# A decoder layer: late weights in two buffers and another order of the engines in the feed-forward stage

## What was changed

The late weights (wl_f) get a second buffer, and their sums are made two groups ahead. The buffer for the second reading of W2 shrinks from eight to four slots, since the second buffer takes the room. The lists of GpSimd, ScalarE, VectorE and TensorE are put in another order; the late chunk's sum is written to hid rather than to late.

```diff
-        wl_f = at("wl_f", 148768, [P, 8, 2, P])
+        wl_f = [at("wl_f0", 148768, [P, 8, 2, P]), at("wl_f1", 214304, [P, 8, 2, P])]
...
-        w2_again = at("w2_again", 206112, [P, 8, D])
+        w2_again = at("w2_again", 206112, [P, 4, D])
...
             def late_weights(g):
-                if g:
-                    sp.wait_ge(f["wlhi"], f0["wlhi"] + g)
-                    sp.wait_ge(f["wllo"], f0["wllo"] + g)
+                if g >= 2:
+                    sp.wait_ge(f["wlhi"], f0["wlhi"] + g - 1)
+                    sp.wait_ge(f["wllo"], f0["wllo"] + g - 1)
...
             def again(n):
-                if n >= 8:
-                    sp.wait_ge(f["ahi"], f0["ahi"] + n - 7)
+                if n >= 4:
+                    sp.wait_ge(f["ahi"], f0["ahi"] + n - 3)
...
             late_sums(0)
-            late_lo(0)
+            late_sums(1)
+            pool.wait_ge(s_b, 16)
...
             early_lo(3)
             second_lo(2)
+            early_lo(4)
+            late_lo(0)
             second_lo(3)
-            early_lo(4)
-            pool.wait_ge(s_b, 16)
+            pool.wait_ge(L[3, "xn"], B)
             for n in range(NG):
-                if n + 1 < NG:
-                    late_sums(n + 1)
-                    late_lo(n + 1)
                 if n + 4 < NG:
                     second_lo(HALF_S[n + 4])
                 if n + 5 < NG:
                     early_lo(n + 5)
+                if n + 1 < NG:
+                    late_lo(n + 1)
+                if n + 2 < NG:
+                    late_sums(n + 2)
                 second_lo(LATE_S[n])
-                if n == 0:
-                    pool.wait_ge(L[3, "xn"], B)
-                g.tensor_tensor(xacc[:, n, :], xacc[:, n, :], b2_sb[:, :], ALU.add).then_inc(s_xb, 1)
+                if n < 4:
+                    bias(2 * n)
+                    bias(2 * n + 1)
...
             p1_copy(0)
+            early_hi(3)
             p1_copy(1)
             act.wait_ge(s_b1, 16 * NF)
-            hidden_early(0)
-            early_hi(3)
             x_second(4)
             x_second(5)
+            hidden_early(0)
             hidden_early(1)
-            p1_copy(2)
+            early_hi(4)
             x_second(6)
             x_second(7)
...
             for g in range(NG):
-                if g + 1 < NG:
-                    late_hi(g + 1)
                 if g + 4 < NG:
                     second_hi(HALF_S[g + 4])
                     p1_copy(g + 4)
+                if g + 1 < NG:
+                    late_hi(g + 1)
+                if g + 1 == NG:
+                    second_hi(LATE_S[g])
+                    hidden_late(g)
                 hidden_second(g, "c22", "g22", 2 * g + 1, late[:, 2])
...
+            for b in range(4):
+                last = v.bn_stats(stats[:, 4 + b, :], xacc[:, 4 + b, :])
+                x_first_lo(b)
+            link(last)
+            layernorm(3, xn3, 1)
...
-                v.tensor_tensor(late[:, 0], p4_bank(g), late[:, 0], ALU.add).then_inc(f["c21"], 1)
+                v.tensor_tensor(hid[:, LATE_S[g] % 2], p4_bank(g), late[:, 0], ALU.add).then_inc(f["c21"], 1)
...
             u2(NG - 1)
             u3(NG - 1)
+            c21(NG - 1)
             u4(NG - 1)
             c22(NG - 1)
-            c21(NG - 1)
+            h_lo(LATE_S[NG - 1])
             c12(NG - 1)
-            h_lo(LATE_S[NG - 1])
...
+            def first_products():
+                pe.wait_ge(c["y"], LAST1)
+                pe.wait_ge(f["welo"], f0["welo"] + 1)
+                pe.wait_ge(L[3, "hi"], 4)
+                pe.wait_ge(f["xf"], f0["xf"] + 4)
+                for k in range(2):
+                    for ch in range(2):
+                        t.matmul(E_bank[k], we_hi[:, 0, 2 * k + ch, :], xB_hi[:, k, ch, :], start=ch == 0, stop=False)
+                        t.matmul(E_bank[k], we_lo[:, 0, 2 * k + ch, :], xB_hi[:, k, ch, :], start=False, stop=False)
+                pe.wait_ge(L[3, "lo"], 4)
...
             for g in range(4, NG - 1):
                 p5(g)
-                y0(LATE_S[g - 1], FIRST)
                 p7(g)
                 p6(g + 1)
+                y0(LATE_S[g - 1], FIRST)
                 p3(g)
                 y0(LATE_S[g - 1], LAST)
                 p4(g)
             p7(NG - 1)
+            p5(NG - 1)
+            p4(NG - 1)
             y0(LATE_S[NG - 2], FIRST)
-            p4(NG - 1)
-            p5(NG - 1)
             p3(NG - 1)
             y0(LATE_S[NG - 2], LAST)
             y0(NF - 1, EVERY)
```

More of the change, by code:

```diff
@@ L193, in decoder_layer @@
         s_weraw = [sem(f"weraw_in{i}") for i in range(2)]
-        s_wlraw = sem("wlraw_in")
+        s_wlraw = [sem(f"wlraw_in{i}") for i in range(2)]
         s_w2raw = [sem(f"w2raw_in{i}") for i in range(2)]
@@ L365, in late_weights @@
             def late_weights(g):
-                if g:
-                    sp.wait_ge(f["wlhi"], f0["wlhi"] + g)
-                    sp.wait_ge(f["wllo"], f0["wllo"] + g)
-                sp.dma_start(wl_f[:, 0:4].rearrange("p (a s) c n -> p a (s c) n", a=2),
-                             w1[2 * g:2 * g + 2].rearrange("a p c n -> p a c n")).then_inc(s_wlraw, 16)
+                if g >= 2:
+                    sp.wait_ge(f["wlhi"], f0["wlhi"] + g - 1)
+                    sp.wait_ge(f["wllo"], f0["wllo"] + g - 1)
+                sp.dma_start(wl_f[g % 2][:, 0:4].rearrange("p (a s) c n -> p a (s c) n", a=2),
+                             w1[2 * g:2 * g + 2].rearrange("a p c n -> p a c n")).then_inc(s_wlraw[g % 2], 16)
             def again(n):
-                if n >= 8:
-                    sp.wait_ge(f["ahi"], f0["ahi"] + n - 7)
-                    if (n - 8) % 3 == 2:
-                        sp.wait_ge(f["alo2"], f0["alo2"] + (n - 8) // 3 + 1)
-                    else:
-                        sp.wait_ge(f["alo"], f0["alo"] + n - 8 - (n - 8) // 3 + 1)
-                sp.dma_start(w2_again[:, n % 8], w2[n]).then_inc(s_x[n % 8], 16)
+                if n >= 4:
+                    sp.wait_ge(f["ahi"], f0["ahi"] + n - 3)
+                    if (n - 4) % 3 == 2:
+                        sp.wait_ge(f["alo2"], f0["alo2"] + (n - 4) // 3 + 1)
+                    else:
+                        sp.wait_ge(f["alo"], f0["alo"] + n - 4 - (n - 4) // 3 + 1)
+                sp.dma_start(w2_again[:, n % 4], w2[n]).then_inc(s_x[n % 4], 16)
             early(0)
@@ L389, in _ @@
             late_weights(0)
+            late_weights(1)
             sp.dma_start(b2_sb[:, :], b2.partition_broadcast(P)).then_inc(s_b, 16)
@@ L396, in _ @@
             for g in range(NG):
-                if g + 1 < NG:
-                    late_weights(g + 1)
+                if g + 2 < NG:
+                    late_weights(g + 2)
                 if g + 5 < NG:
                     early(g + 5)
-                if g < 2:
-                    for n in range(4 * g, 4 * g + 4):
+                if g == 0:
+                    for n in range(4):
                         again(n)
@@ L406, in _ @@
                         second(s_)
-            for n in range(8, NF):
+            for n in range(4, NF):
                 again(n)
@@ L533, in late_sums @@
             def late_sums(n):
[L535 to L540, removed]
+                w = wl_f[n % 2]
+                pool.wait_ge(s_wlraw[n % 2], 16 * (n // 2 + 1))
+                if n >= 2:
+                    pool.wait_ge(f["wlhi"], f0["wlhi"] + n - 1)
+                    pool.wait_ge(f["wllo"], f0["wllo"] + n - 1)
+                g.tensor_tensor(w[:, 4], w[:, 2], w[:, 3], ALU.add).then_inc(f["S0"], 1)
+                g.tensor_tensor(w[:, 6], w[:, 0], w[:, 2], ALU.subtract)
                 pool.wait_ge(f["S0"], f0["S0"] + 2 * n + 1)
-                g.tensor_tensor(wl_f[:, 5], wl_f[:, 4], wl_f[:, 0], ALU.subtract).then_inc(f["S0"], 1)
+                g.tensor_tensor(w[:, 5], w[:, 4], w[:, 0], ALU.subtract).then_inc(f["S0"], 1)
                 pool.wait_ge(f["S0"], f0["S0"] + 2 * n + 2)
-                g.tensor_tensor(wl_f[:, 7], wl_f[:, 1], wl_f[:, 5], ALU.subtract).then_inc(f["S"], 1)
+                g.tensor_tensor(w[:, 7], w[:, 1], w[:, 5], ALU.subtract).then_inc(f["S"], 1)
             def late_lo(n):
                 pool.wait_ge(f["wlhi"], f0["wlhi"] + n + 1)
-                g.tensor_tensor(wl_lo[:, n % 2], wl_f[:, 3:8], wl_hi[:, n % 2], ALU.subtract).then_inc(f["wllo"], 1)
+                g.tensor_tensor(wl_lo[:, n % 2], wl_f[n % 2][:, 3:8], wl_hi[:, n % 2], ALU.subtract).then_inc(f["wllo"], 1)
             early_lo(0)
@@ L556, in _, with bias @@
             late_sums(0)
-            late_lo(0)
+            late_sums(1)
+            pool.wait_ge(s_b, 16)
+            def bias(b):
+                g.tensor_tensor(xacc[:, b, :], xacc[:, b, :], b2_sb[:, :], ALU.add).then_inc(s_xb, 1)
             early_lo(3)
             second_lo(2)
+            early_lo(4)
+            late_lo(0)
             second_lo(3)
-            early_lo(4)
-            pool.wait_ge(s_b, 16)
```

(100 more changed lines are left out.)

## The program it belongs to

```
x = x + self_attention(layernorm(x)) ; x = x + cross_attention(layernorm(x))
h = gelu_tanh(layernorm(x) @ W1 + b1)          # 1024 x 512 @ 512 x 2048
x = x + (nan_to_num(h @ W2) + b2)              # 1024 x 2048 @ 2048 x 512
```

## The kernel as it stood

| | us |
|---|---|
| median of 3 runs | 2148.42 (2142.91 to 2149.89) |
| the profiled execution | 2142.97, span 2141.2 |
| TensorE busy in the span | 2046.0 (96%) |
| VectorE, ScalarE, GpSimd busy | 1460.0, 1042.8, 579.4 |
| last chain, by engine | PE 84%, DVE 8%, issue 4%, ACT 3%, POOL 2% |

### Profiler output for the unedited kernel

How to read it: one execution, slowest core, us unless ns; L and a number is a source line. 1 busy time by engine, 2 the same in 40 slices (tenths; PEclk the granted TensorE clock), 3 DMA queues, 4 the chain that set the end, 5 groups by cost and what they waited for, 6 DMA issues and landing times.

```text
span 2141.2 us, 33014 instructions
## 1 busy us (share of the span) xinstructions
PE 2046.0 (96%) x11304; PEld 1754.7 (82%) x11304; DVE 1460.0 (68%) x2320; ACT 1042.8 (49%) x2268; POOL 579.4 (27%) x456
## 2 busy tenths in 40 slices
PE   4999999999999999999899999999999999978979
PEld 3888888888888888887688888888888888866757
DVE  6777777777777777777666666666666666675436
ACT  3555555555555555555544444444444444445432
POOL 2122122222222122222122222222222222324641
PEclk9999999999999999999999999999999999988999
DMA  7000000000000000011111111111111111022112
GB/s 232 15 21 16 15 20 20 20 10 20 20 20 15 15 20 20 15 45 40 46 42 43 42 42 42 42 42 42 42 42 42 42 42 42 7 60 89 60 35 79
DMA packets 47496, 83.26 MB, mean 39 GB/s; under 512 B 7634, under 2 KB 13906, under 8 KB 46930
## 3 DMA queue, kind: packets, MB, share of 16 engines
q1 hardware_dynamic: 47442, 82.54, 12.3%
HBM read 80.42 MB, written 2.10 MB: 39 GB/s over the span
## 4 chain that ended last, share of the span: by engine, by line
PE 84%; DVE 8%; issue 4%; ACT 3%; POOL 2%; DMA 0%; SPq 0%; DVEq 0%; ACTq 0%; POOLq 0%
PE bank L1397 21%; PE bank L1399 20%; PE bank L1398 20%; PE bank L1457 9%; PE bank L1502 6%; PE bank L1570 1%; PE bank L1571 1%; PE bank L1653 1%; PE bank L1652 1%; PE bank L1627 1%; DVE negmax L1065 1%; DVE V_lo L1059 1%; DVE stats L963 1%; POOL wl_lo L548 1%; DVE pT_lo L1103 1%
## 5 line engine op out<-in xcount | busy, mean ns | idle before, releaser
L1075 DVE SCALAR_TENSOR_TENSOR xacc<-bank,rinv,xacc 128x512 f32<-128x512 f32 x512 | 376.1, 746 | 71.1 <-PE bank L1399 71.0
L585 ACT ACTIVATE pT_hi<-bank 128x512 fp32r<-128x512 f32 x320 | 190.8, 597 | 202.3 <-PE bank L1502 202.0
L1065 DVE TENSOR_REDUCE negmax<-bank 128x1 f32<-128x640 f32 x256 | 210.3, 822 | 36.8 <-PE bank L1457 29.7
L639 ACT ACTIVATE prob<-bank,negmax 128x640 f32<-128x640 f32 x256 | 202.7, 792 | 66.7 <-DVE negmax L1065 66.7
L1103 DVE TENSOR_TENSOR pT_lo<-bank,pT_hi 128x512 fp32r<-128x512 f32 x320 | 218.1, 682 | 2.4 <-ACT pT_hi L585 2.4
L1502 PE MATMUL bank<-ident,prob 128*128 128x128 f32 x1280 | 191.3, 272 | 0.0
L1502 PEld LDWEIGHTS bank<-ident,prob 128*128 128x128 f32 x1280 | 159.3, 140 | 18.7
L455 POOL TENSOR_TENSOR wo_lo<-wo_raw,wo_hi 128x512 fp32r<-128x512 f32 x32 | 41.3, 1292 | 428.3 <-ACT wo_hi L585 428.3
L1397 PE MATMUL bank<-xwv_hi,cT_hi 128*128 128x256 f32 x512 | 144.1, 281 | 3.2 <-DVE xV_lo L1123 3.2
L725 ACT ACTIVATE xprob<-xscore,negmax 128x128 f32<-128x128 f32 x256 | 99.5, 391 | 95.5 <-DVE negmax L1156 95.5
L1398 PE MATMUL bank<-xwv_lo,cT_hi 128*128 128x256 f32 x512 | 144.0, 281 | 0.0
(11 more groups left out here) (224 smaller groups left out, 5911.6 us busy)
## 6 DMA issues: line engine op xcount, KB each, us to landing
wq_raw<-in_wq SPq DMA_DIRECT2D x32, 256.0 KB, 2.7
wo_raw<-in_wo SPq DMA_DIRECT2D x32, 256.0 KB, 2.7
xwv_raw<-in_xwv SPq DMA_DIRECT2D x16, 512.0 KB, 3.4
xwk_raw<-in_xwk SPq DMA_DIRECT2D x32, 256.0 KB, 3.6
xwq_raw<-in_xwq SPq DMA_DIRECT2D x32, 256.0 KB, 3.4
xwo_raw<-in_xwo SPq DMA_DIRECT2D x32, 256.0 KB, 2.7
w_raw<-in_w SPq DMA_DIRECT2D x16, 256.0 KB, 3.1
wl_f<-in_w SPq DMA_DIRECT2D x8, 512.0 KB, 3.6
```

The costliest lines, as they stand in the source:

```text
L585: return s.activation(dst, src, ACT.Copy)
L639: s.activation(prob[:, slot, i, :].rearrange("p (a t) -> p a t", a=2), S_bank[i % 2], ACT.Exp, bias=negmax[:, slot, i:i + 1], scale=1.0, a ...
L1065: v.tensor_reduce(negmax[:, slot, i:i + 1], S_bank[i % 2], mybir.AxisListType.XY, ALU.max, negate=True).then_inc(a["max"], 1)
L1075: v.scalar_tensor_tensor(xacc[:, 4 * half + i, :], M, rinv[:, k, i:i + 1], xacc[:, 4 * half + i, :], ALU.mult, ALU.add).then_inc(sems["y"], 1)
```

## Measured

New time over old: 1.0052, so slower.

| | before | after |
|---|---|---|
| median | 2146.61 us (2142.91 to 2149.89, 9 runs) | 2156.55 us (2154.09 to 2160.64, 9 runs) |
| ratio to before | | 1.0052, 95% interval 1.0038 to 1.0065 |
| span of the profiled execution | 2141.2 us | 2152.8 us |
| TensorE busy in it | 2046.0 us (96%) | 2053.4 us (95%) |

A forecast was written before the change was run, and what follows sets the result against it. The prediction took the feed-forward stage's tensor engine to be bound by what other engines hand it, at both ends. Terms -21 - 6 + 9.6 + 4 = -13.4 us took 2148.42 to 2135 us, 8 times in 10 between 2122 and 2147.

The forecast's parts named there:

- Late groups: Late groups of the feed-forward stage: sums two groups ahead free wl_lo from GpSimd's line and shorten waits, 21 us gained.
- Groups 0 to 2: GpSimd's line early_lo, late_lo, late_sums, second_lo ends 3.2 us too late for TensorE in each group, 9.6 us lost.
- bad case: GpSimd stalls groups 0 to 2 by 5 us or more each, clock falls, ring costs 10 us: near 2156; slower 0.09.
- likeliest case: Whole kernel: the terms sum to -13.4 us, giving 2135 us; chance of faster 0.74.
- Early part: Before the first late product: the 6.2 us wait on we_lo goes, VectorE's chain remains, 6 us gained.
- The end: Second reading of the weights: four slots instead of eight make VectorE and GpSimd wait for loads, 4 us lost.

## Looking back

### Why the prediction was wrong

The forecast was 2135 us; the kernel took 2156.55 us, 0.5% more than before. The main cause is an order of GpSimd's jobs in groups 0 to 2: the low half of the weights that TensorE needs next (second_lo, which writes w_lo) stands behind early_lo, late_lo and late_sums. With second_lo moved ahead of late_sums, and nothing else, the kernel took 2144.1 us, 12.5 us less, and was no longer slower than before (ratio 0.9988). A second fault of order, in TensorE's list of the late groups, cost nearly as much: with that one put right alone the kernel took 12.0 us less.

The forecast changed the time by -13.4 us, the span grew by 11.6 us. Of these 25 us the late groups hold 10.6, the early part 5.9 and the slow clock in group 0 behind it 2.3, GpSimd's line in groups 0 to 2 4.5 and the end 1.5.

- **Late groups: the step that failed.** The forecast said that with the sums two groups ahead wl_lo no longer hangs on GpSimd's line, and took off 21 us: 7.4 us of waits on wl_lo, 8.4 us of waits on hidden_lo and 5 us of low clock. 10.4 us came. The waits on hidden_lo went from this stretch, and the matmuls took 2.9 us less; but the waits on wl_lo were 8.2 us instead of nothing. The line was indeed gone. In the kernel before, ScalarE had to wait 3.09 us for the sums before it could make wl_hi, and 9.5 us passed from p4 to the product that needs wl_lo (p6); after the change it was 6.3 us. What was left had not been looked up: wl_hi has two slots, so wl_hi, and wl_lo after it, must wait for p4 of two groups before, and ScalarE finishes that group's hidden chunk first, as the traces show. The change also moved the first half of y0 from ahead of p6 to behind it, so that only 2.8 us of other products stood between p4 and p6. With all of y0 and p3 moved ahead of p6 the waits went, the stretch fell from 56.05 to 43.45 us, and the kernel took 2144.6 us. That is 23 us under the 66.48 us of before, close to what was forecast for the change itself.
- **Groups 0 to 2: right mechanism, mis-sized.** The forecast added GpSimd's jobs to 8.9 us and took three waits of 3.2 us, 9.6 us in all. The waits were there, 2.98 to 3.00 us each; but the forecast gave no working for its 3.2 us, so that its closeness is in part luck. The term left out what follows a wait: TensorE ran at 1.2 GHz for some 3 us behind each in this trace. From the first late product of group 1 to that of group 4 the span grew by 14.1 us, 9.0 us of more idle time and 5.1 us of slower matmuls. In its bad case the forecast had this fall of the clock; in the likeliest case it had none.
- **Early part: a gain that was not there.** The forecast took off 6 us for the wait on we_lo. That wait went, and one of 4.3 us on xB_lo with it, but the first late product came 44.87 us after the first transposes, as against 44.99 us: VectorE's sums of tokens set it, and TensorE only waited elsewhere, 7.5 us on hidden_lo (2.5 before) and 4.5 us on xS_lo. With two transposes moved ahead of an output product that waits for hidden_lo, the first of these sums began 4.1 us earlier and the first late product came 3.3 us earlier, while TensorE waited 6.1 us on xS_lo. The forecast named VectorE's chain and then didn't add it up. The slow clock behind the 4.5 us cost another 2.3 us in group 0.
- **The end: about right in size.** 4 us were forecast for four slots instead of eight in the second reading of W2, 5.5 us were lost in this stage. The engine that waited for the loads was ScalarE (5.6 us, and 3.4 us before with eight slots), not VectorE and GpSimd as the forecast had it. With eight slots the trace shows 2.2 us of the loss back, while the timed runs show no difference. The rest came with the last product beginning sooner after the last hidden chunk, 2.5 us instead of 8.0 us, while its operands were still being split; that is read from the traces and was not tested by itself.

The forecast's bad case ended near 2156 us, which is what was measured. That is luck: it was made of waits of 5 us or more in groups 0 to 2 and 10 us for the four slots, and 3.0 us and 5.5 us were measured; the late groups, where most was missed, were not in it.

With both orders put right the kernel took 2132.9 us, ratio 0.9926 to before. So what the forecast counted on was there to be had, but not in the order in which the change wrote it.

### What to carry to other kernels

Where an engine works a fixed list, ask of every job who waits for it next, and put the job with the earliest reader first; work made ahead for a group two steps away must not stand before it. When one cause of a wait is taken away, list the other conditions of the same instruction (here the free slot of its output, and what stands ahead of it in its engine's list) and compute when each is met. Look at the clock behind the waits of TensorE and add what it cost: here 9.0 us of idle time in three waits cost 14.1 us, though not every single wait was followed by the lower clock.

### What the runs showed of the hardware

VectorE and GpSimd slowed each other in the early part, which the forecast did not count. VectorE's hidden_lo took 0.69 us when alone; beside GpSimd's wl_lo it took 3.38 us. The timeline of each engine after the change, first VectorE's, then GpSimd's:

```profile
1944.27 0.69 DVE L1263 TENSOR_TENSOR hidden_lo<-hid,hidden_hi 128x512 fp32r<-128x512 f32 x1
...
1946.01 0.68 DVE L1280 TENSOR_TENSOR hid<-bank,part 128x512 f32<-128x512 f32 x1
...
1950.52 3.38 DVE L1263 TENSOR_TENSOR hidden_lo<-hid,hidden_hi 128x512 fp32r<-128x512 f32 x1
```

```profile
1944.90 2.37 POOL L531 TENSOR_TENSOR w_lo<-w_raw,w_hi 128x512 fp32r<-128x512 f32 x1 [14.66 <-ACT w_hi L594]
...
1949.71 3.64 POOL L550 TENSOR_TENSOR wl_lo<-wl_f,wl_hi 128x1280 fp32r<-128x1280 f32 x1 [0.19 <-ACT wl_hi L594]
```

GpSimd's wl_lo ends at 1953.35, and VectorE's instruction 0.55 us later, at 1953.90. The instruction that reads one operand from PSUM (hid <- bank, part) kept its 0.68 us beside GpSimd's w_lo. The Trainium skill states in "SBUF — State Buffer", section "Who interferes with whom", that a VectorE instruction with two SBUF inputs contends with a GpSimd instruction that reads SBUF, that the ports they share are an exclusive lock, and that "Issue order, not op shape, decides who blocks"; the trace agrees, with 3.38 us against 0.69 us for the instruction that came second. What this costs the kernel was not tried by itself. It is no difference between the two kernels: before the change a sum of tokens on VectorE took 3.80 us beside GpSimd's wl_lo, and another of the same size, begun just ahead of wl_lo, took 1.22 us.

What TensorE's clock did behind a wait was not the same each time. In the kernel in which only p6 was moved in groups 4 to 6, the three waits on w_lo before that were again 2.98 to 2.99 us. Behind the first the matmuls ran at 1.2 GHz for 6.1 us, behind the second for 3.4 us, and behind the third they stayed at 2.4 GHz, 0.23 us apart:

```profile
2032.07 0.47 PE L1408 MATMUL bank<-w_hi,hidden_hi 128*128 128x512 f32 x1 [2.99 <-POOL w_lo L531]
2032.38 0.40 PE L1409 MATMUL bank<-w_lo,hidden_hi 128*128 128x512 f32 x1
2032.61 0.39 PE L1410 MATMUL bank<-w_hi,hidden_lo 128*128 128x512 f32 x1
```

Taken together the slow stretches came to 9.5 us there and 8.9 us in the changed kernel, and from the first late product of group 1 to that of group 4 both took as long (60.98 and 60.84 us).
